# Layer 0's experts on routed tokens in tiles of 128 with weights loaded per tile, and the last graph's sort spread over later stages

## The chip, the cores and the metric

The kernel runs on one core of one Trainium2 chip. The metric is the device time of one execution in microseconds (us); with several executions it is their median. TensorE (PE) multiplies, VectorE (DVE) and ScalarE (ACT) work on rows, GpSimd (POOL) issues the indirect transfers (gathers and scatters), and the SyncE queue (SP) issues the plain ones. PEld is PE's weight load.

## The reference, cut to what matters

Two layers, each a graph step, a mixing step and an expert step on `x` of 3125 nodes by 256. The expert step of layer 0 and the graph inside layer 1's experts are what the change touches:

```python
def _L0_ffn_ref(x, router_w, router_b, W1, b1, W2, b2):
    B, K, D = (512, 16, 256); E = 32; H = int(D * 0.25)      # 32 experts, hidden 64
    xf = x.reshape(-1, D)
    idx = jnp.argmax(xf @ router_w.T + router_b, axis=-1)     # one expert per token
    h = jax.nn.relu(jnp.einsum('nd,ndh->nh', xf, W1[idx]) + b1[idx])
    return jax.nn.relu(jnp.einsum('nh,nhd->nd', h, W2[idx]) + b2[idx])
...
    xn = _layernorm(x, axis=-1)
    x = x + _L0_gnn_ref(xn, src, dst, edge_weight, ...) + _L0_mix_ref(xn[None], ...)[0]
    x = x + _L0_ffn_ref(_layernorm(x, axis=-1)[None], ...)[0]
    xn = _layernorm(x, axis=-1)
    x = x + _L1_gnn_ref(xn, edge_index, ...) + _L1_mix_ref(xn[None], ...)[0]
    x = x + _L1_ffn_ref(_layernorm(x, axis=-1)[None], ..., L1_ffn_edge_index)[0]   # 32768 edges, "the last graph"
```

## The kernel before, in words

Tokens stand in 25 tiles of 128 (`NT`, `P`). The kernel is a row of blocks, with a barrier of all engines between two blocks. The ones that matter here, in order: `normalize` with the tag n1 (layer norm, then each tile transposed into `xnT`); `route0` (logits of 32 experts, the chosen one as a one-hot row `hot`, transposed to `hotT`); `experts0`; `normalize` with the tag n2; `project1` (queries, keys and values of layer 1's graph; POOL scatters each tile's queries with two indirect transfers); `mix1` (layer 1's mixing: keys, then a loop that turns 25 tiles and adds up a context, a short fold, then a loop that adds 25 output tiles to `x`); then `attend_edges`, which opens with POOL's gathers of keys and values.

`experts0` computes every expert for every token. For each of 5 groups of 5 tiles it walks 16 chunks of 128 hidden columns, two experts to a chunk; `make_hidden` multiplies all 640 tokens of the group, adds a large negative number where the token has another expert (`off`, `sel`), and `add_output` adds the chunk's share to `p_o`. All weights are loaded once.

The last graph's 32768 edges are sorted by destination in the same block (class `Places`). They come in 20 ranks of 13 columns of 128 edges. For each rank SP loads a row of destinations, DVE makes a one-hot of it and counts (`rank_and_place`), PE looks up the base places (`fetch`, 26 small matmuls), DVE closes the rank, and POOL scatters the 13 columns (`scatter`, line 1212). 25 more scatters place the loops (line 1202). The sorted list is first read by layer 1's experts, at the end of the kernel. The order on each engine is the order of the code; nothing is scheduled by a planner.

Of the kernel before, what the change touches and what calls it, by code (L numbers as in the profile page):

```python
# [42 lines left out]
HI = 25  # L43
GE = 32768
GB = 13
QB = 4
GT = GB * QB * 5
PAD = NP - 1
# [13 lines left out]
def linker(eng, sem, base=0):  # L62
# [3 lines left out]
    def link(ins):  # L66
# [11 lines left out]
                                           "so_loops_sent", "a1_got0", "a1_got1", "a1_fetched"])  # L78
# [58 lines left out]
def normalize(nc, tag, S, xn, xnT):  # L137

    with ExitStack() as stack:
# [11 lines left out]
        with nc.Block() as block:  # L151

# [757 lines left out]
def layer0_graph(nc, io, S):  # L910

    with ExitStack() as stack:
# [4 lines left out]
        agg = c.sb("agg", [P, NT, D])  # L917
# [14 lines left out]
def layer0_experts(nc, io, S):  # L932

    with ExitStack() as stack:
        c = Scope(nc, stack, "e0")
        hot = c.sb("hot", [P, NT, NX])
        hotT = c.sb("hotT", [NX, NP])
        off = c.sb("off", [NX, NP], BF16)
        weights = (c.sb("w1", [128, KC, NX * HX]), c.sb("w2", [128, NC0, D]), c.sb("b1", [128, NC0]), c.sb("b2", [NX, D]))
        weights_in = c.sem("weights_in")  # L940
        route0(nc, io, S, hot, hotT, off, weights, weights_in)
        experts0(nc, io, S, hotT, off, weights, weights_in)


def route0(nc, io, S, hot, hotT, off, weights, weights_in):


    with ExitStack() as stack:
        c = Scope(nc, stack, "r0")
        rw = c.sb("rw", [128, KC, NX])  # L950
        rb = c.sb("rb", [1, NX])
        logits = c.sb("logits", [P, NT, NX])
        order = c.sb("order", [P, NX])
        top = c.sb("top", [P, NT])
        half = 512 // NX
        p_l = [c.ps(f"l{i}") for i in range(2)]
        p_t = [c.ps(f"t{i}") for i in range(2)]
        loaded, made, routed, dve, turned, copied = [
            c.sem(x) for x in ("loaded", "made", "routed", "dve", "turned", "copied")]
        with nc.Block() as block:  # L960

            @block.sync
            def _(sp):
                sp.dma_start(rw[:, :, :], io["L0_ffn_router_w"].rearrange("(k p) n -> p k n", p=128)).then_inc(loaded, 16)
                sp.dma_start(rb[:, :], io["L0_ffn_router_b"].rearrange("(a n) -> a n", a=1)).then_inc(loaded, 16)
                w1, w2, b1, b2 = weights
                sp.dma_start(w1[:, :, :], io["L0_ffn_W1"].rearrange("(k p) n -> p k n", p=128)).then_inc(weights_in, 16)
                sp.dma_start(w2[:, :, :], io["L0_ffn_W2"].rearrange("(c p) n -> p c n", p=128)).then_inc(weights_in, 16)
                sp.dma_start(b1[:, :], io["L0_ffn_b1"]).then_inc(weights_in, 16)
                sp.dma_start(b2[:, :], io["L0_ffn_b2"]).then_inc(weights_in, 16)  # L970

            @block.gpsimd
            def _(pool):

                pool.iota(order[:, :], [[-1, NX]], base=NX, channel_multiplier=0,
                          allow_small_or_imprecise_dtypes=True).then_inc(made, 1)

            @block.tensor
            def _(pe):
                pe.wait_ge(loaded, 32)  # L980
                for t in range(NT):
                    o = p_l[t // half][0:P, (t % half) * NX:(t % half + 1) * NX]
                    for k in range(KC):
                        pe.matmul(o, S.xnT[:, k, t * P:(t + 1) * P], rw[:, k, :], start=(k == 0), stop=False)
                    mm = pe.matmul(o, S.ones[0:1, 0:P], rb[0:1, :], start=False, stop=True)
                mm.then_inc(routed, 1)
                pe.wait_ge(dve, 7)
                for t in range(NT):
                    if t >= 2:
                        pe.wait_ge(copied, t - 1)  # L990
                    pe.transpose(p_t[t % 2][0:NX, 0:P], hot[:, t, :], S.ident[0:P, 0:P]).then_inc(turned, 1)

            @block.scalar
            def _(a):
                for t in range(NT):
                    a.wait_ge(turned, t + 1)
                    a.activation(hotT[:, t * P:(t + 1) * P], p_t[t % 2][0:NX, 0:P], ACT.Copy).then_inc(copied, 1)

            @block.vector
            def _(v):  # L1000
                link = linker(v, dve)
                v.wait_ge(routed, 1)
                v.wait_ge(made, 1)
# [12 lines left out]
                v.wait_ge(copied, NT)
                link(v.tensor_scalar(off[:, :], hotT[:, :], 1.0, BIG, ALU.subtract, ALU.mult))


def experts0(nc, io, S, hotT, off, weights, weights_in):  # L1020


    B = U * P
    CUT = ((0, 3 * P, 0), (3 * P, B, 512))
    with ExitStack() as stack:
        c = Scope(nc, stack, "f0")
        w1, w2, b1, b2 = weights
        sel = c.sb("sel", [NX, NC0, 2, HX], BF16)
        hot = c.sb("hot", [NX, B])
        hid = c.sb("hid", [128, 2, B])  # L1030
        p_h = [c.ps(f"h{i}", (128, 1024)) for i in range(2)]
        p_o = c.ps("o", (128, 1536))
        sort = Places(c, S)
        names = ("made", "hidden", "active", "staged", "done", "added")
        made, hidden, active, staged, done, added = [c.sem(x) for x in names]
        with nc.Block() as block:

            @block.sync
            def _(sp):
# [12 lines left out]
            def _(pe):
                pe.wait_ge(weights_in, 4 * 16)
# [65 lines left out]
class Places:  # L1119

# [1346 lines left out]
```

## Time and profile before

| | us |
|---|---|
| median of 3 runs | 3323.95 (3316.53 to 3331.23) |
| profiled execution, its time | 3316.74 |
| its span | 3314.8 |
| n1, route0 and experts0: first DVE instruction of n1 to first of n2 | 722.42 to 1283.91 |
| project1's query scatters on POOL, first to last start | 1344.21 to 1429.54 |
| last addition of mix1; first gather of attend_edges | 1567.04; 1568.42 |

Times in the table's last three lines are counted from the start of the span. "Busy" leaves out register and branch instructions; "issue" is idle time for which the profile shows no wait; PEclk is TensorE's granted clock, 1.00 being 2.4 GHz and 0.50 being 1.2 GHz.

### The profile page before, as it was taken

How to read it: one execution, taken by the hardware profiler on the slowest of the kernel's cores; microseconds unless marked ns; L12 is line 12 of the kernel's file. 1: busy time of each engine (PE TensorE's matmuls, PEld its weight loads, DVE VectorE, ACT ScalarE, POOL GpSimd, SP SyncE). 2: the span in 40 equal slices, each digit the busy share in tenths (PEclk: the TensorE clock that was granted, in tenths of full speed). 3: DMA queues.
4: the chain of work that ended last, by engine and by line, in shares of the span. 5: the costliest groups of instructions: out<-in, count | busy, mean ns of one | idle time of the engine just before them, and what ended most of it. 6: DMA issues, size and time to landing. Idle time of an engine off the chain costs nothing. (4 is left out here: it accounts for less than half of the span.)

```text
span 3314.8 us, 28723 instructions
## 1 busy us (share of the span) xinstructions
PE 1864.6 (56%) x7676; PEld 1276.2 (39%) x7676; DVE 1760.6 (53%) x3923; ACT 1059.6 (32%) x3079; POOL 1780.3 (54%) x1796
## 2 busy tenths in 40 slices
PE   5772566227999994979323233333107489980083
PEld 3332344125666662344222222222104267760062
DVE  6667686672433434111799999999824520000725
ACT  3443243201111111120576767767400023220021
POOL 3777467732766652410777777777360027777020
PEclk8775566556999996985555555555555579995586
DMA  7765356412110110410788888888530010010011
GB/s 248 241 203 185 119 193 204 158 36 73 43 42 31 42 31 10 145 60 13 246 272 283 270 282 273 281 271 276 173 100 7 0 50 9 9 10 9 1 51 39
DMA packets 159849, 413.54 MB, mean 125 GB/s; under 512 B 44607, under 2 KB 79185, under 8 KB 152383
## 3 DMA queue, kind: packets, MB, share of 16 engines
q0 software_dynamic: 94400, 235.12, 24.4%
q1 hardware_dynamic: 63149, 175.66, 14.3%
q10 hardware_dynamic: 2194, 1.59, 0.2%
q8 instruction: 37, 0.61, 0.1%
q14 instruction: 69, 0.57, 0.1%
HBM read 275.44 MB, written 146.94 MB: 127 GB/s over the span
## 5 line engine op out<-in xcount | busy, mean ns | idle before, releaser
L1601 POOL DMA_INDIRECT ae_kv<-s_keys_values,graph_src x416 | 399.8, 961 | 264.3 <-POOLq L1437 137.9
L341 POOL DMA_INDIRECT f_rows<-s_table,graph_src x416 | 423.1, 1017 | 213.8 <-issue 109.1
L1658 ACT ACTIVATE ae_kv<-ae_kv,ae_arg 128x64 f32<-128x64 f32 x1664 | 402.6, 333 | 1.7
L1212 POOL DMA_INDIRECT s_sorted<-f_z_record,f_z_place_i x260 | 278.0, 1069 | 152.4 <-issue 95.8
L1616 PE MATMUL ae_p_t<-ae_types_bf,ae_pick 52*64 52x512 bf16 x104 | 65.6, 631 | 458.8 <-ACT ae_hotT L1643 453.6
L2030 POOL DMA_INDIRECT a_ring<-s_gat,a_ring_i x281 | 267.1, 951 | 97.9 <-issue 83.7
L682 DVE SCALAR_TENSOR_TENSOR f_sums<-f_sums,graph_keep,f_rows 128x256 f32<-128x256 f32 x416 | 202.0, 486 | 165.4 <-ACT f_rows L530 154.3
L1606 POOL DMA_INDIRECT ae_pair<-s_queries,graph_pair_row x208 | 200.9, 966 | 63.4 <-issue 63.4
L1630 PE MATMUL ae_p_r<-ae_rel,ae_hotT 64*128 64x64 f32 x832 | 190.7, 421 | 76.4 <-ACT ae_hotT L1645 76.4
L1630 PEld LDWEIGHTS ae_p_r<-ae_rel,ae_hotT 64*128 64x128 f32 x832 | 181.1, 327 | 102.2 <-ACT ae_hotT L1645 101.7
L1063 PE MATMUL f_p_h<-sort_xnT,e_w 128*128 x640 | 215.6, 460 | 7.4 <-POOL f_sel L1047 7.4
L530 ACT ACTIVATE f_rows<-f_rows,sort_w 128x256 f32<-128x256 f32 x416 | 174.6, 497 | 125.1 <-DMA f_rows<-s_table,graph_src 125.1
L2068 DVE COPY f_values<-a_ring 128x384 f32 (+2 forms) x18 | 12.2, 677 | 360.8 <-DMA a_ring<-s_gat,a_ring_i 360.8
L1616 PEld LDWEIGHTS ae_p_t<-ae_types_bf,ae_pick 52*64 52x64 bf16 x104 | 12.8, 124 | 492.3 <-ACT ae_hotT L1643 480.4
L2282 PE MATMUL a_p_hidden<-f_xnT,a_w 128*128 x640 | 188.1, 440 | 24.7 <-DVE a_b_parts L117 24.7
L1098 ACT ACTIVATE f_hid<-f_p_h,e_b 128x384 f32<-128x384 f32 (+1 forms) x160 | 75.7, 525 | 381.7 <-PE f_p_h L1065 381.7
L1072 PE MATMUL f_p_o<-e_w,f_hid 128*128 128x256 f32 x800 | 192.7, 389 | 0.0
L2296 PE MATMUL a_p_out<-a_w,a_hid 128*128 128x256 f32 x800 | 186.2, 382 | 0.3 <-ACT a_hid L2326 0.3
L1738 DVE SCALAR_TENSOR_TENSOR ae_sums<-ae_sums,graph_keep,ae_kv 128x256 f32<-128x256 f32 x364 | 177.5, 488 | 13.0
L2296 PEld LDWEIGHTS a_p_out<-a_w,a_hid 128*128 128x128 f32 x800 | 150.3, 190 | 24.2 <-issue 4.0
L1072 PEld LDWEIGHTS f_p_o<-e_w,f_hid 128*128 128x128 f32 x800 | 145.8, 190 | 25.8
L2282 PEld LDWEIGHTS a_p_hidden<-f_xnT,a_w 128*128 128x128 f32 x640 | 123.8, 194 | 77.3 <-issue 27.8
(571 smaller groups left out, 3735.9 us busy)
## 6 DMA issues: line engine op xcount, KB each, us to landing
s_sums<-f_sums SPq DMA_DIRECT2D x104, 512.0 KB, 2.9
s_sums<-ae_sums SPq DMA_DIRECT2D x52, 1024.0 KB, 5.4
f_z_row<-in_edge_row SPq DMA_DIRECT2D x20, 832.0 KB, 4.2
s_queries<-in_x SPq DMA_DIRECT2D x3, 3200.0 KB, 13.9
f_rows<-s_table,graph_src POOLq DMA_INDIRECT x416, 3.0
ae_kv<-s_keys_values,graph_src POOLq DMA_INDIRECT x416, 4.4
a_ring<-s_gat,a_ring_i POOLq DMA_INDIRECT x281, 2.4
s_sorted<-f_z_record,f_z_place_i POOLq DMA_INDIRECT x260, 2.2
```

What stands on the lines that cost most here:

```text
L341: pool.indirect_dma_start(out=rows[:, n % WR, j, :], out_offset=None, in_=io["table"], in_offset=bass.IndirectOffsetOnAxis(ap=S.src[:, t:t ...
L682: step(v.scalar_tensor_tensor(sums[:, n % WR, j, :], before, S.keep[:, t:t + 1], rows[:, n % WR, j, :], ALU.mult, ALU.add))
L1063: pe.matmul(o, w1[:, k, ch * 128:(ch + 1) * 128], S.xnT[:, k, bass.ds(n0 + lo, hi - lo)], start=(k == 0), stop=False)
L1072: mm = pe.matmul(p_o[0:P, u * D:(u + 1) * D], hid[:, ch % 2, u * P:(u + 1) * P], w2[:, ch, :], start=False, stop=(ch == NC0 - 1), skip_gro ...
L1212: pool.indirect_dma_start(out=io["sorted"], out_offset=bass.IndirectOffsetOnAxis(ap=self.place_i[:, i, j:j + 1], axis=0), in_=self.record[ ...
L1601: pool.indirect_dma_start(out=kv[:, n % AR, j, :], out_offset=None, in_=io["keys_values"], in_offset=bass.IndirectOffsetOnAxis(ap=S.src[:, ...
L1606: pool.indirect_dma_start(out=pair[:, n % AR, j, :], out_offset=None, in_=io["queries"].rearrange("(r two) d -> r (two d)", two=2), in_off ...
L1630: mm = pe.matmul(p_r[n % 2][:, j * HD:(j + 1) * HD], hotT[:, n % 2, j * P:(j + 1) * P], rel[:, :], start=True, stop=True)
L1658: ins = a.activation(part, part, ACT.Copy, scale=arg[:, n % 2, h, j + 1:j + 2])
L2030: pool.indirect_dma_start(out=ring[:, i, j, :], out_offset=None, in_=io["gat"], in_offset=bass.IndirectOffsetOnAxis(ap=ring_i[:, i, j:j + ...
L2282: mm = pe.matmul(p_hidden[ch % 2][:, at:at + hi - lo], w1[:, k, ch * 128:(ch + 1) * 128], S.xnT[:, k, bass.ds(t0 * P + lo, hi - lo)], star ...
L2296: mm = pe.matmul(p_out[0:P, u * D:(u + 1) * D], hid[:, ch % 2, u * P:(u + 1) * P], w2[:, ch, :], start=False, stop=(ch % NCH1 == NCH1 - 1) ...
```

## The change

1. The blocks n1, `route0` and `experts0` become one block, `layer0_experts`. Each token gets a slot in a list grouped by expert, each expert's part rounded up to whole tiles of 128; that is at most 56 tiles (`ET`). SP fills the list `slots` in DRAM with zeros (14 stores of 512 KB), DVE works out the slots and each tile's expert, POOL scatters the 25 tiles of tokens into `slots`.
2. The tile loop: PE transposes a tile, multiplies it by its expert's two 64-column weights and then by the 65 rows of the second weights (the bias is the 65th), ACT takes both results, stores of four tiles go to `outs`. SP reads the expert's number from memory into a register and issues two weight loads per tile, eight tiles ahead (`EW`). At the end POOL gathers the 25 tiles back and DVE adds them to `x`.
3. The sort is spread: 3 ranks on DVE before the tile loop and 5 between its tiles, 2 in `project1`, 5 in `mix1`'s turning loop and 5 in its output loop. POOL's scatters of ranks 0 to 5 stand in `layer0_experts`, 6 and 7 in n2, 8 and 9 in `project1`, 10 to 19 in `mix1`. POOL no longer waits for a rank's own scatters to land.
4. `agg` and `xnT` share memory for the whole kernel; the weights are laid out per expert by the host.

The diff, cut:

```diff
+ET = (NP + NX * (P - 1)) // P
+EW = 8
+NB = GT // GB
+EARLY_RANKS = 3
+MID_RANKS = 8
+MID_SCATTERS = 6
+RANK_EVERY = 11
...
+def layer0_experts(nc, io, S, sort):
...
+                def load_weights(i):
+                    if i >= EW:
+                        sp.wait_ge(out_made, i - EW + 1)
+                    e = sp.value_load(expert_i[0:1, i:i + 1], min_val=0, max_val=NX - 1)
+                    sp.dma_start(w1[:, i % EW, :], io["L0_ffn_W1"][bass.ds(e, 1), :, :].rearrange("a p n -> p (a n)")
+                                 ).then_inc(w_in[i % EW], 16)
+                    sp.dma_start(w2[:, i % EW, :], io["L0_ffn_W2"][bass.ds(e, 1), :, :].rearrange("a p n -> p (a n)")
+                                 ).then_inc(w_in[i % EW], 16)
...
+                sp.wait_ge(scattered, 16 * NT)
+                for g in range(3):
+                    load_rows(g)
+                for i in range(EW, ET):
+                    load_weights(i)
+                    if i % 4 == 0 and 3 <= i // 4 + 1 < EG:
+                        load_rows(i // 4 + 1)
+                    if i in ROW_AT:
+                        sort.load_row(sp, io, ROW_AT[i])
...
+                pool.wait_ge(zeroed, 16 * EG)
+                pool.wait_ge(placed, 1)
+                for t in range(NT):
+                    pool.indirect_dma_start(
+                        out=io["slots"], out_offset=bass.IndirectOffsetOnAxis(ap=slot[:, t:t + 1], axis=0),
+                        in_=xn[:, t, :], in_offset=None, bounds_check=ET * P - 1, oob_is_err=False).then_inc(scattered, 16)
+                for n in range(MID_SCATTERS):
+                    sort.scatter(pool, io, n)
+                for i in range(2):
+                    pool.wait_ge(y_out[i], 16 * (EG // 2))
+                for t in range(NT):
+                    pool.indirect_dma_start(
+                        out=back[:, t, :], out_offset=None, in_=io["outs"],
+                        in_offset=bass.IndirectOffsetOnAxis(ap=slot[:, t:t + 1], axis=0),
+                    ).then_inc(fetched[t // U], 16)
...
+                for i in range(ET + 2):
+                    if i < ET:
+                        turn_rows(i)
+                    if 1 <= i <= ET:
+                        make_hidden(i - 1)
+                    if i >= 2:
+                        make_out(i - 2)
+                    n, at = EARLY_RANKS + i // RANK_EVERY, i % RANK_EVERY
+                    if n < MID_RANKS and at == 3:
+                        sort.fetch(pe, n, p_g)
...
+    def scatter(self, pool, io, n):
+
+        pool.wait_ge(self.ready, n + 1)
+        if n >= 2:
+            pool.wait_ge(self.sent[n % 2], 16 * GB * (n // 2))
+        for j in range(GB):
+            pool.indirect_dma_start(
+                out=io["sorted"], out_offset=bass.IndirectOffsetOnAxis(ap=self.place_i[:, n, j:j + 1], axis=0),
+                in_=self.record[:, n, j, :], in_offset=None,
+                bounds_check=GN - 1, oob_is_err=False).then_inc(self.sent[n % 2], 16)
...
+        RANKS = {4: MID_RANKS, 14: MID_RANKS + 1}
+                    if t - 6 in RANKS:
+                        sort.scatter(pool, io, RANKS[t - 6])
+                    if t - 3 in RANKS:
+                        sort.fetch(pe, RANKS[t - 3], p_g)
+                    if t in RANKS:
+                        sort.rank(v, S, RANKS[t], p_g)
...
+    FIRST = MID_RANKS + 2
+    TURN_RANKS = {5 * i + 2: FIRST + i for i in range(5)}
+    ADD_RANKS = {5 * i + 3: FIRST + 5 + i for i in range(5)}
+            @block.gpsimd
+            def _(pool):
+                for n in range(FIRST, NB):
+                    sort.scatter(pool, io, n)
+                sort.all_sent(pool)
+                for n in TURN_RANKS.values():
+                    sort.rank(v, S, n, p_g0)
+                    if t in ADD_RANKS:
+                        sort.rank(v, S, ADD_RANKS[t], p_g1)
```

POOL's queue before, from the block of experts0 to project1: the 20 ranks are a loop of two, all in one block (`f_z_record` holds a rank's records, `p_qk` a tile of queries; `so_sent` counts landed scatters).

```order
L1202 DMA s_sorted<-f_z_loop_rec,sort_loop_i 35968x2 x24
L1207 UNCONDITIONAL_BRANCH
L1207 ISA
L1212 DMA s_sorted<-f_z_record,f_z_place_i 35968x2 [waits f0_z_ready]
L1212 DMA s_sorted<-f_z_record,f_z_place_i 35968x2 x12
L1216 ISA
L1209 REGISTER_ALU [waits all_so_sent0]
```

POOL's queue in the changed kernel, at the end of project1 and the start of mix1 (the last three tiles' query scatters, the barrier, then ranks 10, 11, 12 of ten).

```order
L1528 DMA s_queries<-p_qk,graph_query_row 6402x256
L1497 UNCONDITIONAL_BRANCH [waits all_q1_scattered3,all_q1_scattered2,all_q1_scattered4,all_q1_scattered1,all_q1_scattered0]
L1627 UNCONDITIONAL_BRANCH [waits barrier_Pool_Activation_PE_DVE_SP_gather]
L1360 DMA s_sorted<-sort_z_record,sort_z_place_i 35968x2 [waits all_so_sent0,all_z_ready]
L1360 DMA s_sorted<-sort_z_record,sort_z_place_i 35968x2 x12
L1360 DMA s_sorted<-sort_z_record,sort_z_place_i 35968x2 [waits all_so_sent1,all_z_ready]
L1360 DMA s_sorted<-sort_z_record,sort_z_place_i 35968x2 x12
```

What moved: half of the sort's scatters now stand in mix1, where POOL had nothing before.

SP's queue in the changed kernel, in the tile loop: one register load from `expert_i`, then the two weight loads, with a load of four tiles of `rows` between.

```order
L1009 DMA e_rows<-s_slots 128x4x256 [waits all_e0_scattered]
L1009 DMA e_rows<-s_slots 128x4x256 x2
L1014 TENSOR_LOAD e_expert_i [waits e0_out_made]
L1014 ISA x2
L1015 ISA
L1015 DMA e_w<-in_L_ffn_W 128x129
L1017 ISA
L1017 DMA e_w<-in_L_ffn_W 65x256
L1009 DMA e_rows<-s_slots 128x4x256 [waits e0_x_turned]
```

The register load is new on SP: before, no engine's queue had one.

DVE's queue in the changed kernel, in the tile loop: a rank's pieces (lines 1305 to 1328) stand between the copies of transposed tiles (line 1225).

```order
L1305 TENSOR_SCALAR sort_z_row_lo<-sort_z_row 128x1664 [waits all_z_rows_in0]
L1225 COPY e_xT<-e_p_b 128x256 [waits e0_hidden,e0_x_turned,all_z_step]
L1310 CAST sort_z_parts<-sort_counts 128x325
L1311 TENSOR_TENSOR sort_z_parts<-sort_counts,sort_z_parts 128x325 [waits all_z_step]
L1312 TENSOR_SCALAR sort_z_hotT<-sort_z_row_lo,all_row 128x1664
L1225 COPY e_xT<-e_p_b 128x256 [waits e0_hidden,e0_x_turned]
L1318 SCALAR_TENSOR_TENSOR sort_z_junk,sort_z_rank<-sort_z_row,sort_rdstf,sort_below 128x128 x3
L1225 COPY e_xT<-e_p_b 128x256 [waits e0_hidden,e0_x_turned,all_z_step]
```

A rank is no longer one run of DVE work there, but seven pieces in eleven tiles.

## Rows read from the trace of the kernel before

**Rows 1.** Busy times by stretch: stretch, length, engines' busy us, PEclk, DMA share, GB/s

```profile
20.00:40.00 20.00, 20.00 (x112) 17.23 (x111) 16.53 (x62) 12.42 (x40) 0.00 (x0) 1.00 0.35 113
750.00:788.00 38.00, 38.00 (x150) 34.84 (x150) 0.00 (x0) 0.00 (x0) 0.00 (x0) 0.51 0.32 111
820.00:1265.00 445.00, 441.08 (x2147) 295.35 (x2146) 168.69 (x742) 74.79 (x158) 289.52 (x271) 0.98 0.11 35
1284.00:1321.00 37.00, 16.02 (x50) 7.21 (x50) 28.68 (x84) 9.39 (x25) 0.00 (x0) 0.50 0.00 0
1345.00:1425.00 80.00, 80.00 (x230) 35.17 (x229) 9.76 (x23) 13.75 (x23) 44.75 (x47) 1.00 0.41 142
1490.00:1565.00 75.00, 75.00 (x144) 40.02 (x144) 10.11 (x24) 0.00 (x0) 0.00 (x0) 0.50 0.00 0
```

**Rows 2.** Timeline: start, length, engine, line, operation [idle before]; the stage's two ends

```profile
722.42 12.22 DVE L156 BATCH_NORM_STATS2 n_stats<-all_x  x25 [0.61 <-PEq L926]
...
1283.91 0.43 DVE L156 BATCH_NORM_STATS2 n_stats<-all_x  x1 [16.84 <-PEq L104]
```

**Rows 3.** Groups of 700 to 1310 us: busy us, mean ns, idle before

```profile
L1212 POOL DMA_INDIRECT s_sorted<-f_z_record,f_z_place_i x260 | 278.0, 1069 | 152.4 <-issue 95.8 <-DVEq L1193 56.7
```

**Rows 4.** Timeline of the front's table loop, one tile, and DVE's groups of five

```profile
25.43 0.38 PE L354 MATMUL f_p_b<-all_ident,f_rows 128*128 128x128 f32 x2
...
25.65 1.03 PE L363 MATMUL f_p_o<-f_wg,sort_xnT 128*128 128x256 f32 x4
...
26.23 1.72 DVE L592 BATCH_NORM_STATS2 f_stats<-all_x 128x6 f32<-128x256 f32 x5
...
26.51 0.38 PE L354 MATMUL f_p_b<-all_ident,f_rows 128*128 128x128 f32 x2
```

**Rows 5.** Timeline of route0: one DVE step over 128x800

```profile
790.36 0.99 DVE L1009 TENSOR_TENSOR e_hot<-r_logits,r_top 128x800 f32<-128x800 f32 x1
```

**Rows 6.** Timeline of one rank: PE's fetch, DVE's rank, POOL's scatters beside it

```profile
871.74 0.92 PEld L1162 LDWEIGHTS f_p_z_g<-f_z_parts,f_z_hotT 128*128 128x128 bf16 x26
...
872.90 0.50 DVE L1185 TENSOR_TENSOR f_z_picked<-f_p_z_g,sort_hot_hi 128x325 f32<-128x325 f32 x1 [12.58 <-PE f_p_z_g L1162]
...
874.87 1.08 DVE L1173 TENSOR_SCALAR f_z_row_lo<-f_z_row 128x1664 int32<-128x1664 int32 x1 [0.25 <-DVE f_z_place_i L1192]
875.41 1.40 POOL L1212 DMA_INDIRECT s_sorted<-f_z_record,f_z_place_i  x1 [0.30 <-issue]
...
877.11 1.73 POOL L1212 DMA_INDIRECT s_sorted<-f_z_record,f_z_place_i  x1 [0.31 <-issue]
...
881.45 0.08 DVE L1180 DVE_READ_ACCUMULATOR f_z_junk<-f_z_row,sort_rdstf,sort_below 128x1 f32 x1
```

**Rows 7.** DMA issues: KB each, median us from issue to landing

```profile
s_sums<-f_sums SPq DMA_DIRECT2D x104, 512.0 KB, 2.9
...
f_rows<-s_table,graph_src POOLq DMA_INDIRECT x416, 3.0
...
s_sorted<-f_z_record,f_z_place_i POOLq DMA_INDIRECT x260, 2.2
```

**Rows 8.** Timeline: SP's time for one issue, a short one and the longest

```profile
749.89 6.74 SPq L969 DMA_DIRECT2D e_b<-in_L_ffn_b  x1
...
1322.39 0.34 SPq L1342 DMA_DIRECT2D p_bias<-in_L_gnn_bq  x1
```

**Rows 9.** Timeline: POOL's query scatters of project1, tiles 10 and 24

```profile
1379.83 0.98 POOL L1364 DMA_INDIRECT s_queries<-p_qk,graph_query_row  x1 [1.84 <-ACT p_qk L1399]
...
1429.54 0.98 POOL L1364 DMA_INDIRECT s_queries<-p_qk,graph_query_row  x1 [0.30 <-issue]
```

**Rows 10.** Timeline: mix1's turning ready, context, last addition, next block's first gather

```profile
1461.66 0.17 DVE L1519 MEMSET x_ctx<- 128x128 f32 x1
...
1567.04 0.42 DVE L1531 TENSOR_TENSOR all_x<-all_x,x_p_k 128x256 f32<-128x256 f32 x1 [2.73 <-PE x_p_k L1490]
...
1568.42 0.99 POOL L1601 DMA_INDIRECT ae_kv<-s_keys_values,graph_src  x1 [137.90 <-POOLq L1437]
```

More of the change, by code:

```diff
@@ L945, in route0 @@
-def route0(nc, io, S, hot, hotT, off, weights, weights_in):
-    with ExitStack() as stack:
-        c = Scope(nc, stack, "r0")
+        xn = c.sb("xn", [P, NT, D])
+        stats = c.sb("stats", [P, NT, 6])
+        mean, diff, var, std, rstd = [c.sb(x, [P, NT]) for x in ("mean", "diff", "var", "std", "rstd")]
         rw = c.sb("rw", [128, KC, NX])
         rb = c.sb("rb", [1, NX])
-        logits = c.sb("logits", [P, NT, NX])
         order = c.sb("order", [P, NX])
[L954 to L959, printed above, removed]
+        best = c.sb("best", [P, NT])
@@ new lines, in layer0_experts @@
+        hot = c.sb("hot", [P, NX, NT])
+        upto = c.sb("upto", [P, NX, NT])
+        fresh = c.sb("fresh", [P, NX, NT])
+        many, tiles, ends, start, base = [c.sb(x, [P, NX]) for x in ("many", "tiles", "ends", "start", "base")]
+        tiles_i = c.sb("tiles_i", [P, NX], I32)
+        slotf, slot = c.sb("slotf", [P, NT]), c.sb("slot", [P, NT], I32)
+        expert, expert_i = c.sb("expert", [1, ET]), c.sb("expert_i", [1, ET], I32)
+        rows = c.sb("rows", [128, 3, 4, D])
+        zero = rows.rearrange("p g j d -> p g (j d)")[:, 0, :]
@@ L972, in _ @@
+                for n in range(max(ROW_AT.values()) + 1, MID_RANKS + 2):
+                    sort.load_row(sp, io, n)
+                sort.pad_stored(sp)
             @block.gpsimd
@@ L983, in _ @@
-                    for k in range(KC):
[L984 to L991, printed above, removed]
+                    turn(t)
@@ new lines, in make_hidden @@
+                def make_hidden(i):
+                    pe.wait_ge(w_in[i % EW], 32 * (i // EW + 1))
+                    pe.wait_ge(x_copied, i + 1)
+                    if i >= 2:
+                        pe.wait_ge(active, i - 1)
+                    for k in range(KC):
+                        mm = pe.matmul(p_h[i % 2][0:HX, 0:P], w1[:, i % EW, k * HX:(k + 1) * HX], xT[:, i % 3, k, :],
+                                       start=(k == 0), stop=(k == KC - 1))
+                    mm.then_inc(hidden, 1)
@@ L999, in _ @@
+                for i in range(ET):
+                    activate(i)
+                    if i >= 1:
+                        take_out(i - 1)
+                take_out(ET - 1)
             @block.vector
```

485 lines of the change are left out of this document (289 added, 196 removed).

## The prediction, made blind

> **What bounds the kernel now.** I read the busy times by stretch first [rows 1]. In experts0 (820 to 1265 us) PE is busy 441 of 445 us at a granted clock of 0.98, DVE 169, ACT 75: PE is the bound, at its full 2.4 GHz. The reader is to see in the same view that the later stretches differ: project1 (1345 to 1425) is PE-bound at 1.00, mix1's output loop (1490 to 1565) is PE-bound at 0.50, and POOL is idle in n2 and in mix1. The timeline gives the two ends of what is replaced: n1, route0 and experts0 take 1283.9 - 722.4 = 561.5 us [rows 2]. POOL's 260 scatters of the sort cost 278 us of busy time and lie in the shadow of PE there [rows 3]. So two questions decide: how long the new block is, and what POOL's scatters cost where they have no such shadow.
>
> **The new block, on the clock of the old trace** (start 722.4).
> - Statistics: DVE's groups of five take 1.72 us [rows 4], 25 tiles 8.6, then about 2.8 for mean, variance and root and 1.3 to the first transposed tile, both read off as small chains of 0.2 us steps: 735.
> - Turning and routing: route0's 25 tiles take 38.0 us at 0.51 [rows 1], 1.52 each. The turning of a tile now stands between them. In the front it is 0.22 us at full clock (25.65 - 25.43, [rows 4]), 0.44 at half. 25 x 1.96 = 49: 784. At full clock the whole would be 25 us; below I keep half, as route0 itself ran at it with PE never idle.
> - Slots: some five wide steps of 0.99 us [rows 5], a scan over the same 800 elements, and about fifteen small ones of 0.2 to 0.4: about 10 us, 794. The zero stores (14 of 512 KB) and the 25 loop scatters started 60 us before and are hidden; without that cover the scatters alone would cost 25 x 1.3 = 32 us.
> - Scattering 25 tiles: POOL's undisturbed issue takes 0.98 + 0.30 = 1.28 us [rows 9], 32 us: 826.5; landing 3.0 [rows 7]; first rows in (2.9) and turned: 834. DVE's three early ranks (26 us) and the first eight weight pairs fit under this.
> - The tile loop, 56 tiles. In the front a tile of two transposes and 4 x 256 columns takes 26.51 - 25.43 = 1.08 us at clock 1.00 [rows 4]. The new tile has two transposes and 4 x 128 + 2 x 256 columns, the same 1024. At full clock that is 1.08, at half 2.18. Which clock? No row shows this mix, and the two PE-bound loops nearest in form disagree: front 1.00, mix1's output 0.50 [rows 1]. I take half, narrowly: mix1's output loop mixes partly filled operands with full ones, as this one does (64 columns, 65 rows), while the front's are 128 by 128 throughout; but experts0, with some of 32 rows, ran at 0.98. Five fetches of 0.92 us at full clock [rows 6], 1.8 at half, add 0.15 a tile: 2.33. 56 x 2.33 = 130.5: 964.5.
> - DVE in it: a copy (0.42) per tile and a rank per eleven. A rank is (874.87 - 0.25) - 872.90 = 1.7 us for the close and 881.53 - 874.87 = 6.7 for the rest, 8.4 to 8.6 [rows 6]; that makes 1.2 us a tile, hidden under 2.33; at full clock it would show.
> - SP in it: two issues of 0.34 us or more [rows 8] and a register load that no row shows. Lower bound 0.9 us a tile; upper bound a round trip like a small transfer's landing, 2.2 [rows 7], so 3.1. I take about 2, hidden.
> - Last store 4 us, 25 gathers 32.5, landing and last addition 4.5, barrier and clearing 4: 1009.5. POOL's ranks 0 to 5 (78 scatters, 107 us from 826.5, to 933) are hidden under the loop.
> The block gives 1283.9 - 1009.5 = **-274 us**.
>
> **The sort where it stands now.** A scatter beside DVE's ranks costs more: mean 1.07 busy [rows 3] plus 0.30, 1.37 us; the rows show 1.40 and 1.73 us of busy time where a 128x1664 DVE step runs beside it [rows 6]. "SBUF — State Buffer" of the Trainium skill, section "Who interferes with whom", says that some DVE forms hold a port pair that GpSimd needs, and the second to come fully blocks. If every such step blocked POOL for its whole length (1.08 + 0.33 + 1.08 a rank), mix1 would be some 11 us longer than by the mean; the trace shows about half of that, and the sum goes by the mean.
> - n2: 26 scatters, 33 to 36 us, under a block of 37 us [rows 1]. Nothing; if it ran over, a few us.
> - project1: POOL is the later engine there. DVE holds rank 8 after tile 4 until PE's fetch behind tile 7, then closes; PE waits for one value copy, about 3.3 us. After tile 10's query scatters (1379.8 + 2.6) POOL had 49 us to go before [rows 9]; now 28 x 1.28 + 26 x 1.37 = 71.5. Rank 9's stall is hidden under POOL's backlog. 3.3 + 71.5 - 48.2 = **+27 us**.
> - mix1: rank 10 starts on DVE at 1461.8 [rows 10] and is ready 8.6 later, 1470.4. From then POOL has 130 scatters x 1.37 = 178 us, to 1648.4; landing 2.2 and the barrier 1.2: attend_edges' first gather at 1651.8 instead of 1568.4 [rows 10], **+83 us**. DVE and PE are late too, but less: five ranks in a row (5 x 8.6) end at 1505, so the output loop, 25 tiles at its old pace of 75 us for 24 [rows 1], with five fetches of 1.8 and the last rank's rest in it, has its last addition near 1602. Rank 19 is ready by then, while POOL is still at rank 17 or 18. Bounds: undisturbed 1.28, 167 us, +72; every scatter at 1.73 + 0.30 would be the other end, 264 us, which only one scatter in thirteen shows; I put the upper end at 1.73 a scatter in all, +130.
>
> Sum: -274 + 27 + 83 = -164. On the profiled execution's own 3316.7 (2 us around its span of 3314.8) that is 3153; the median of the runs stands 7.2 higher, 3324, so **3160 us**.
>
> **Rivals.**
> 1. *The tile loop at full clock.* For it: front and project1. The loop is then about 1.45 us a tile (DVE's pieces stand in PE's way), 81 us, and ends at 915; POOL's ranks, until 933, hold the gathers. Gain 35 more: 3125. With routing at full clock too, 3100. The skill's "TensorE: Matmul & The Clock Gate", Part 1, says that the default state is throttled and activity releases it; by that rule a loop that keeps PE busy runs like this rival. Against it stand 75 us of mix1 with PE never idle at 0.50, and PE's waits for DVE's pieces.
> 2. *SP sets the pace.* 48 pairs x 3.1 + 8 for its other loads from 829.5, so the loop ends at 992: 27 more, 3187. Nothing in the trace of before speaks against it, as it has no register load.
> 3. *POOL slower in mix1* (1.73 a scatter): 47 more, 3207.
> 4. *The sort stays hidden*, as if POOL had slack: 3160 - 110 = 3050. The counts speak against it: 130 x 1.28 = 167 us is more than mix1's 130 us.
> 5. *Slower than before:* SP's queue backs up and each weight pair blocks it for as long as the issue at 749.89 did, 6.74 us [rows 8]. 48 x 6.74 = 324 us, loop end 1153, +189: 3349. It decides from 5.6 us a tile on (130.5 + 164 + 17 over 56); at 5.3 nothing is gained. Against it: that issue stood behind 4 MB, a weight pair is 132 KB.
>
> **How the numbers follow.** Forecast 0.42, rival 1 0.27, rival 2 0.12, rival 3 0.09, rival 4 0.03, rival 5 0.04, the rest 0.03. 0.5% is 17 us, about what a measurement of this kernel can tell from no change. All cases but rival 5 and a part of the rest are faster by more: faster 0.94, same 0.02, slower 0.04. The range reaches from routing at full clock to above POOL's upper end: 3100 to 3215. The likeliest case's own range, from the bounds of the scatter's price and of the ten small steps, is 3145 to 3180.
>
> **What would show it.** In the changed profile: first DVE step of n2 near 1010 (right from 1000 to 1020); granted clock near 0.50 in the tile loop and a tile's spacing of 2.2 to 2.4 us, ended by PE and not by a wait for `w_in`; POOL's 78 scatters over before the stores land. Project1 about 27 us longer, with POOL's last query scatter as its end. In mix1 POOL busy without a break from rank 10 on, 130 scatters in about 178 us, and DVE's last addition some 45 us before the first gather of attend_edges. The prediction is wrong if SP waits stand ahead of each tile's hidden matmul, if the clock is 1.00 in the loop, or if mix1 ends with DVE.

## The result and the profile after

The changed kernel takes 3184.66 us (median of 4 runs, 3175.23 to 3188.52), the kernel before 3324.24 us (4 runs): ratio 0.9576, 95% interval 0.9547 to 0.9606. The forecast was 3160 us, range 3100 to 3215, 0.94 for faster. The profiled execution has a span of 3186.8 us against 3314.8, so 128.0 us went; I had written 164. Cut at the same instructions in both traces, the difference falls into these stages (the last column is the prediction's; all in us):

| stage | before | after | change | predicted |
|---|---|---|---|---|
| start of the span to first DVE step of n1 / of the new block | 722.4 | 728.4 | +6.0 | 0 |
| from there to n2 | 561.5 | 313.5 | -248.0 | -274 |
| n2 to the first query scatter | 60.3 | 59.2 | -1.1 | 0 |
| first to last query scatter (project1) | 85.3 | 110.9 | +25.6 | +27 |
| last query scatter to mix1's ranks | 32.1 | 34.3 | +2.2 | 0 |
| mix1's ranks to attend_edges' first gather | 106.8 | 192.2 | +85.4 | +83 |
| from there to the end | 1746.4 | 1748.3 | +1.9 | 0 |

n2, project1 and mix1 came out within 3 us of what was written. Most of the miss (26 of 36 us) is in the new block; 6 more are in the front, ahead of the new block. The block's milestones, from the timeline of the changed kernel (start, length, engine, line, operation; POOL's first and last scatter into `slots`, PE's first and last tile, the first gather, n2):

```profile
728.37 8.27 DVE L1174 BATCH_NORM_STATS2 e_stats<-all_x 128x6 f32<-128x256 f32 x25 [0.30 <-PEq L941]
...
787.17 0.46 DVE L1191 TENSOR_REDUCE e_best<-e_p_b 128x9 f32<-128x288 f32 x1 [10.83 <-PE e_p_b L1082]
...
800.00 2.13 POOL L1053 DMA_INDIRECT s_slots<-e_xn,e_slot  x1 [35.77 <-DVEq L1212]
...
835.18 0.99 POOL L1053 DMA_INDIRECT s_slots<-e_xn,e_slot  x1 [0.30 <-issue]
...
844.29 1.12 PE L1103 MATMUL e_p_b<-all_ident,e_rows 128*128 128x128 f32 x4 [15.91 <-DMA e_rows<-s_slots]
...
993.51 2.08 PE L1121 MATMUL e_p_b<-e_w,e_hid 65*128 65x256 f32 x4
...
999.72 0.99 POOL L1061 DMA_INDIRECT graph_agg<-s_outs,e_slot  x1 [58.88 <-DMA s_outs<-e_made_y]
...
1041.88 12.25 DVE L171 BATCH_NORM_STATS2 n_stats<-all_x  x25 [6.20 <-PEq L114]
```

Counted from the block's start (722.4 in the prediction, 728.4 here): routed 58.8 (predicted 61.6), slots placed 71.6 (71.6), scattered 107.8 (104.1), loop start 115.9 (111.6), loop end 267.2 (242.1), n2 313.5 (287.1). So 25 us of the miss arise up to the loop's end, 21 of them in the loop: 151.3 us instead of 130.5.

Busy times of the changed kernel by stretch, the columns as in [rows 1] (PE, PEld, DVE, ACT and POOL in this order): routing, the tile loop twice, project1, and mix1's turning and output loops.

```profile
740.00:765.00 25.00, 25.00 (x108) 23.37 (x108) 7.58 (x24) 5.76 (x15) 18.75 (x19) 0.50 0.70 265
850.00:880.00 30.00, 30.00 (x117) 19.53 (x118) 12.60 (x48) 8.22 (x22) 22.99 (x24) 0.50 0.58 166
930.00:960.00 30.00, 30.00 (x116) 19.37 (x115) 12.48 (x47) 8.21 (x22) 8.71 (x8) 0.50 0.61 176
1095.00:1212.00 117.00, 91.93 (x302) 40.40 (x300) 26.38 (x97) 14.94 (x25) 75.66 (x75) 0.89 0.38 125
1290.00:1392.00 102.00, 86.12 (x286) 47.04 (x286) 52.69 (x214) 0.00 (x0) 79.45 (x75) 0.50 0.11 35
```

PE is busy without a gap in the loop at a granted clock of 0.50: the bound and the clock are as forecast. From the timeline, SP's issues ahead of the loop, where nothing holds them up, and one tile on PE (first multiplication, second, transposes, next tile's first), and one of the five fetches with the row behind it:

```profile
805.45 0.40 SPq L1017 DMA_DIRECT2D e_w<-in_L_ffn_W  x1
806.82 0.36 SPq L1015 DMA_DIRECT2D e_w<-in_L_ffn_W  x1
807.36 0.37 SPq L1017 DMA_DIRECT2D e_w<-in_L_ffn_W  x1
808.71 0.35 SPq L1015 DMA_DIRECT2D e_w<-in_L_ffn_W  x1
...
874.25 1.12 PE L1113 MATMUL e_p_b<-e_xT,e_w 128*64 128x128 f32 x4
875.30 1.22 PE L1121 MATMUL e_p_b<-e_w,e_hid 65*128 65x256 f32 x2
876.32 0.63 PE L1103 MATMUL e_p_b<-all_ident,e_rows 128*128 128x128 f32 x2
876.88 1.12 PE L1113 MATMUL e_p_b<-e_xT,e_w 128*64 128x128 f32 x4
...
881.57 0.90 PE L1298 MATMUL e_p_z_g<-sort_z_parts,sort_z_hotT 128*128 128x25 bf16 x26
882.31 0.67 PE L1103 MATMUL e_p_b<-all_ident,e_rows 128*128 128x128 f32 x2
```

A tile takes 876.88 - 874.25 = 2.63 us without a fetch, where I had 2.18. A fetch takes 882.31 - 881.57 = 0.74 us, where I had 1.8 (0.15 a tile). SP unhindered needs 808.71 - 806.82 = 1.89 us a tile, of which 806.82 - 805.45 - 0.40 = 0.97 are the register load: hidden under 2.63, "about 2" was right. The waits between 850 and 990 us (waiting engine, output and line, released by: us, times, longest) name for PE's weight loads only `issue`, and no wait for `e_w` is among them:

```profile
PEld e_p_b L1113 <- issue: 17.2, 52, 0.3
PEld e_p_b L1121 <- issue: 17.2, 52, 0.3
```

In mix1 POOL works without a break: 130 scatters from 1255.8 to 1434.0, 178.2 us, 1.371 each; I had written 178 and 1.37. The view of one tile's instructions gives their shortest, median and longest in ns, and the timeline the ends of the stage on DVE and POOL:

```profile
L1360 POOL DMA_INDIRECT s_sorted<-sort_z_record,sort_z_place_i x130: 983/985/1772, 1255.8 to 1433.1; - x130
```

```profile
1255.15 1.03 DVE L1305 TENSOR_SCALAR sort_z_row_lo<-sort_z_row 128x1664 int32<-128x1664 int32 x1
...
1256.99 1.08 DVE L1312 TENSOR_SCALAR sort_z_hotT<-sort_z_row_lo,all_row 128x1664 bf16<-128x1664 int32 x1
...
1257.33 1.59 POOL L1360 DMA_INDIRECT s_sorted<-sort_z_record,sort_z_place_i  x1 [0.30 <-issue]
...
1384.60 0.42 DVE L1719 TENSOR_TENSOR all_x<-all_x,x_p_k 128x256 f32<-128x256 f32 x1
...
1438.55 0.99 POOL L1791 DMA_INDIRECT ae_kv<-s_keys_values,graph_src  x1 [4.50 <-POOLq L1610]
```

DVE's last addition stands 54 us before the first gather ([rows 10] answer to both). The scatter beside the 1.08 us step takes 1.59 instead of 0.98 us, 0.6 more. It starts when 1256.99 + 1.08 - 1257.33 = 0.74 us of the step are left, so it is held for nearly all of what is left and not for the whole step. This agrees with the sentence quoted from the Trainium skill ("SBUF — State Buffer", "Who interferes with whom"), that the second to come fully blocks. What was too high is the bound that I had drawn from it, with both wide steps counted in full; the mean was the right price.

### The profile page after: what moved, and what is told of

It reads as the page before. It is cut to its first block and busy times, and to the rows that moved or that the text cites. A ratio compares the mean times of both kernels' runs of the same rounds, so it can differ in the third digit from the quotient of the medians.

```text
span 3186.8 us, 25796 instructions
## 1 busy us (share of the span) xinstructions
PE 1576.2 (49%) x6453; PEld 1086.7 (34%) x6453; DVE 1790.8 (56%) x3968; ACT 1021.1 (32%) x3006; POOL 1830.3 (57%) x1848
## 5 line engine op out<-in xcount | busy, mean ns | idle before, releaser
L1791 POOL DMA_INDIRECT ae_kv<-s_keys_values,graph_src x416 | 400.7, 963 | 131.0 <-issue 111.6
L1360 POOL DMA_INDIRECT s_sorted<-sort_z_record,sort_z_place_i x260 | 272.2, 1047 | 131.5 <-issue 77.4
L545 ACT ACTIVATE f_rows<-f_rows,edge_w 128x256 f32<-128x256 f32 x416 | 175.2, 496 | 134.5 <-DMA f_rows<-s_table,graph_src 134.5
L2516 ACT ACTIVATE a_hid<-a_p_hidden,a_b 128x384 f32<-128x384 f32 (+1 forms) x160 | 75.6, 524 | 219.3 <-PE a_p_hidden L2472 219.2
L1888 DVE TENSOR_TENSOR ae_kv<-ae_p_k,ae_pair 128x2048 f32<-128x2048 f32 x52 | 119.2, 2292 | 1.8
L1891 DVE TENSOR_REDUCE ae_score<-ae_kv 128x32 f32<-128x2048 f32 x52 | 119.0, 2288 | 1.8
L1833 ACT ACTIVATE ae_hotT<-ae_p_t,ae_minus_row 64x512 f32<-64x512 f32 x104 | 70.2, 675 | 155.0 <-PE ae_p_t L1806 155.0
```

What stands on the lines that cost most here:

```text
L545: ins = a.activation(row, row, ACT.Copy, scale=S.w[:, t:t + 1])
L1360: pool.indirect_dma_start(out=io["sorted"], out_offset=bass.IndirectOffsetOnAxis(ap=self.place_i[:, n, j:j + 1], axis=0), in_=self.record[ ...
L1791: pool.indirect_dma_start(out=kv[:, n % AR, j, :], out_offset=None, in_=io["keys_values"], in_offset=bass.IndirectOffsetOnAxis(ap=S.src[:, ...
```

## The experiments

Eleven runs were made; one of them is the changed kernel once more. Ratios are to the kernel before, with the 95% interval; "changed" is 0.9576.

| run | median us | ratio | block | project1 | mix1 | rest |
|---|---|---|---|---|---|---|
| before | 3324.24 | 1 | 561.5 | 85.3 | 106.8 | 1746.4 |
| changed | 3184.66 | 0.958 | 313.5 | 110.9 | 192.2 | 1748.3 |
| scatters late | 3129.57 | 0.944 (0.941, 0.948) | 294.2 | 113.3 | 139.3 | 1761.4 |
| full operands | 3150.55 | 0.949 (0.948, 0.951) | 277.3 | 113.3 | 192.1 | 1745.8 |
| fixed expert | 3180.52 | 0.958 (0.956, 0.959) | 310.4 | 113.4 | 192.0 | 1745.8 |
| sort in block | 3277.85 | 0.986 (0.983, 0.989) | 524.3 | 85.3 | 107.2 | 1747.5 |
| one load | 3129.76 | 0.942 (0.940, 0.944) | 255.9 | 113.3 | 192.1 | 1747.0 |
| all edits | 3060.24 | 0.922 (0.919, 0.924) | 244.8 | 97.1 | 139.6 | 1762.9 |
| wide only | 3150.84 | 0.948 (0.946, 0.951) | 276.8 | 110.8 | 192.1 | 1749.4 |
| project clear | 3126.69 | 0.943 (0.940, 0.945) | 296.7 | 97.0 | 139.6 | 1761.9 |
| rebalanced | 3041.40 | 0.917 (0.915, 0.918) | 244.5 | 97.0 | 140.0 | 1747.5 |
| changed again | 3163.18 | 0.954 (0.952, 0.956) | 292.4 | 113.4 | 192.1 | 1744.8 |
| no one-row | 3162.22 | one run | 297.7 | 110.8 | 191.8 | 1745.5 |

The last four columns are lengths in the profiled execution, cut as in the first table.

**1. Scatters late.**

```diff
+LATE = 11
+MIX_SCATTERS = range(10, LATE)
...
+FINISH_SCATTERS = range(12, 18)
...
-                for n in range(FIRST, NB):
+                for n in MIX_SCATTERS:
                     sort.scatter(pool, io, n)
...
+                for n in FINISH_SCATTERS:
+                    S.sort.scatter(pool, io, n)
```

> Edit: POOL's scatters of ranks 11 to 19 (117 of the 130 in mix1) leave mix1; rank 11 goes behind attend_edges' last gather, 12 to 17 into the block that finishes the graph, 18 and 19 into the last normalize. DVE's and PE's work in mix1 stays. My theory (mix1 ends with POOL's backlog of scatters, which is idle in those later stages): mix1 then ends with DVE's last addition at 1384.6 us on the changed kernel's clock, attend_edges' first gather comes at about 1386.5 instead of 1438.6, 52 us earlier, later stages keep their length: time 3133 us. Rival (POOL's work only moves its delay, or later stages have no room): 3170 to 3190. Second rival (the ranks on DVE and PE set mix1's end in truth): less than 10 us gained, DVE's last addition within 3 us of the first gather already.

Mix1 is 192.2 - 139.3 = 52.9 us shorter. POOL's backlog was mix1's end. The late stages are 13 us longer. POOL's 26 scatters of the last normalize start where this row of the run stands:

```profile
2443.39 0.98 POOL L1369 DMA_INDIRECT s_sorted<-all_z_late_record,all_z_late_place  x1 [29.99 <-SPq L166]
```

They end at 2476.6, 8.5 us behind that stage's last copy of a transposed tile (2468.1). The block's 19 us less were no part of the edit (see 7). So the time, 3 us from the theory's 3133, is so near by luck: 19 us came in elsewhere and 13 went.

**2. Fixed expert, and the sort in one block.** Two runs on the new block: without SP's register load, and with ranks 8 to 19 of the sort behind the tile loop, so that the whole sort is in the block.

```diff
-                    e = sp.value_load(expert_i[0:1, i:i + 1], min_val=0, max_val=NX - 1)
+                    e = i % NX
```

> Edit: SP takes the expert of tile i as i modulo 32, a constant, with no register load; the output is then not the reference's, the amount of work is the same. Theory (PE is the bound of the tile loop, SP is hidden): 2.63 us a tile as before, 0 to 3 us gained, 3182 to 3188 us. Rival (SP's register load holds the loop up somewhere): each of the 48 later tiles about 1 us shorter, 3135 to 3150 us.

The loop keeps its 2.63 us a tile and PE its 130.00 of 130.00 us busy; 4 us of the median are within the spread of the runs. SP did not pace the loop.

```diff
+                for n in range(MID_SCATTERS, NB):
+                    sort.scatter(pool, io, n)
```

> Edit: the new experts alone, with the whole sort kept in their block: ranks 6 and 7 are scattered before the gathers, ranks 8 to 19 on DVE, PE and POOL behind the tile loop; n2, project1 and mix1 as in the kernel before. Theory (POOL's serial scatters set whatever stage they stand in): 156 scatters of 1.3 us behind the gathers, block end at about 1239 instead of 1042, +197; project1 back by 28, mix1 by 86: net +83, 3268 us. Rival (spreading costs as much as it hides, since POOL's total work is the same): 3185 us, no difference.

The lines shown are POOL's, behind its gathers, with `MID_SCATTERS` at 8. The new experts alone are worth 1.4% only; block 524.3 - 313.5 = 211 us longer, 14 more than the 197 I wrote; project1 and mix1 back at the lengths of before. The sort's new places are thus worth 93 us, though POOL issues the same number of scatters.

**3. Full operands.** The disputed choice of the prediction was the clock.

```diff
-                        mm = pe.matmul(p_h[i % 2][0:HX, 0:P], w1[:, i % EW, k * HX:(k + 1) * HX], xT[:, i % 3, k, :],
+                        mm = pe.matmul(p_h[i % 2][:, 0:P], w1[:, i % EW, k * HX:(k + 2) * HX], xT[:, i % 3, k, :],
```

> Edit: in the tile loop the first weights are taken 128 columns wide instead of 64 (the upper 64 result rows are not used) and the second ones 128 rows deep instead of 65 (zeros below), with the same number of streamed columns; seven tiles of weights ahead instead of eight for room. If partly filled operands are what keeps the clock at 0.50 there (the choice I made in the prediction): the loop runs at 1.00 and about 1.45 us a tile instead of 2.63, ends near 926 instead of 996, POOL's scatters end at 941 and the gathers start there: 55 to 60 us gained, 3127 us. Rival (the form of the operands does not matter, and the clock stays low for the stops between matmuls or the history before): 0.50, 2.63 us a tile, 3185 us.

Half right. The granted clock is 0.95 from 845 to 870 us and 0.75, 0.89 and 0.88 in the three stretches of 30 us behind it, and a tile takes 853.51 - 852.41 = 1.10 us, less than the 1.45 that I expected; but 34 us came, not 58, and against the changed kernel's second occasion (7), whose loop was faster, it is 13. PE's rows of this kernel show the next bound:

```profile
852.41 0.38 PE L1110 MATMUL e_p_b<-all_ident,e_rows 128*128 128x128 f32 x2
852.62 0.61 PE L1120 MATMUL e_p_b<-e_xT,e_w 128*128 128x128 f32 x4
853.07 0.60 PE L1128 MATMUL e_p_b<-e_w,e_hid 128*128 128x256 f32 x2
853.51 0.38 PE L1110 MATMUL e_p_b<-all_ident,e_rows 128*128 128x128 f32 x2
...
867.32 0.87 PE L1120 MATMUL e_p_b<-e_xT,e_w 128*128 128x128 f32 x4 [2.97 <-DMA e_w<-in_L_ffn_W]
867.99 1.06 PE L1128 MATMUL e_p_b<-e_w,e_hid 128*128 128x256 f32 x2
868.84 0.64 PE L1110 MATMUL e_p_b<-all_ident,e_rows 128*128 128x128 f32 x2
869.27 1.06 PE L1120 MATMUL e_p_b<-e_xT,e_w 128*128 128x128 f32 x4
870.12 1.06 PE L1128 MATMUL e_p_b<-e_w,e_hid 128*128 128x256 f32 x2
```

Weights come late: SP's 1.9 us a tile and row loads between are more than PE's 1.1, and after such a gap the clock is at 0.50 again. There a tile of full operands takes 870.97 - 868.84 = 2.13 us (its next row starts at 870.97), about twice 1.10, and not the 2.63 of the changed kernel.

**4. Wide only.**

> Edit: of the two operands only the first is filled (128 columns of first weights instead of 64); the second multiplication keeps its 65 rows. If that alone lifts the granted clock to 1.00: about 3150 us as with both. If the 65 rows keep it down: 2.63 us a tile at 0.50, 3185 us. In between (the clock goes up and down): 3160 to 3175. I take the second, as a half-filled multiplication of 512 columns stays in each tile.

The edit is the one of the diff above without the 128 rows of the second weights. My expectation was wrong: 3150.84 us, as with both, and this kernel's rows at 1.00 keep the short tile with 65 rows:

```profile
860.29 0.38 PE L1106 MATMUL e_p_b<-all_ident,e_rows 128*128 128x128 f32 x2
860.51 0.61 PE L1116 MATMUL e_p_b<-e_xT,e_w 128*128 128x128 f32 x4
860.96 0.60 PE L1124 MATMUL e_p_b<-e_w,e_hid 65*128 65x256 f32 x2
861.39 0.38 PE L1106 MATMUL e_p_b<-all_ident,e_rows 128*128 128x128 f32 x2
```

So it is the 64 columns of the first weights that lengthen the tile, and not the 65 rows of the second.

**5. One load.**

```diff
-                    sp.dma_start(w1[:, i % EW, :], io["L0_ffn_W1"][bass.ds(e, 1), :, :].rearrange("a p n -> p (a n)")
-                    sp.dma_start(w2[:, i % EW, :], io["L0_ffn_W2"][bass.ds(e, 1), :, :].rearrange("a p n -> p (a n)")
+                    sp.dma_start(w12[:, i % EW, :], io["L0_ffn_W12"][bass.ds(e, 1), :, :].rearrange("a p n -> p (a n)")
```

> Edit: the full operands of the run before, and both weights of an expert packed into one array (129 and 256 columns, zeros below row 65), so that SP issues one load a tile instead of two beside its register load; eight tiles ahead. With full operands and two loads the loop ran at 2.0 us a tile, with waits for the weights, while SP's own pace was 1.9 to 2.1 us a tile. Theory (SP's pace, register load and issues, had become the bound there): SP now needs about 1.4 to 1.5 us a tile, PE 1.1 to 1.3, the loop lasts 80 to 90 us instead of 116, POOL's rank scatters end at about 941 and the gathers start there: 3127 us. Rival (the weights' bytes, more of them now, 197 KB a tile, bound it): the loop stays at 2 us or more a tile, 3150 us or more.

As expected: the loop lasts 83 us (846.2 to 929.3), PEclk 1.00 from 870 to 930, and the time is 3129.76 us. With half as many issues and more bytes it is faster, so issues were the bound in experiment 3. This kernel also loads eight tiles ahead and that one seven; but SP waited there for a free buffer for only 6.3 us between 850 and 955 us, so the room was not what held it.

**6. Project clear, all edits, rebalanced.**

> Edit: mix1's scatters of ranks 11 to 19 late, as in the first run, and POOL's scatters of ranks 8 and 9 moved out of project1 to the start of mix1. DVE's and PE's share of the ranks stays in project1. Theory (project1 ends with POOL, whose queue holds the 26 scatters behind the queries; mix1 has room for them before rank 10): project1's last query scatter comes 110.9 - (85.3 + 2 x 3.3) = 19 us earlier, mix1 stays at DVE's length: 3129.6 - 19 = 3110 us. Rival (PE's stalls behind the two ranks are what lengthens project1): no more than 5 us gained, 3125 us.

```diff
-                    if t - 6 in RANKS:
-                        sort.scatter(pool, io, RANKS[t - 6])
```

Project1 is 113.3 - 97.0 = 16 us shorter than in experiment 1 (expected 19). What remains over before is 11.7 us, for two ranks that I had put at 3.3 each. PE's rows show where it goes (the fetch, and the starts of the next two tiles):

```profile
1101.68 0.82 PE L1305 MATMUL p_p_z_g<-sort_z_parts,sort_z_hotT 128*128 128x25 bf16 x26
1104.92 3.75 PE L1559 MATMUL p_p_qk<-p_w,n_xnT 128*128 128x512 f32 x4 [2.42 <-DVE graph_agg L1587]
...
1110.96 1.98 PE L1559 MATMUL p_p_qk<-p_w,n_xnT 128*128 128x512 f32 x4
```

Fetch and wait take 1104.92 - 1101.68 = 3.24 us, as written. Then the granted clock is at 0.50 for 6.8 us, and the tile takes 1110.96 - 1104.92 = 6.04 us instead of 3.50. The half clock behind the wait is what I had left out. The median fell by 3 us only, and its runs spread over 23 us, more than the edit is worth. The profiled one, 3112.80 us with a mean granted clock of 0.627, has the tile loop at 1.00 at first (7); the other three stand at 3125 to 3136 us and 0.621. They may be runs with the loop at 0.50 throughout, which no profile of them shows. The stage's length is what decides, and it speaks for POOL's queue.

> Edit: everything that the runs pointed to. Full operands and one load a tile; POOL scatters ranks 0 to 4 in the block of layer 0's experts, 5 and 6 in n2, none in project1, 7 to 10 in mix1, 11 in attend_edges behind its last gather, 12 to 17 in the block that finishes the graph, 18 and 19 in the last normalize. Theory (POOL's scatters cost only where the stage has no other bound): the gathers of the experts start near 932 instead of 1000, project1 is 19 us shorter, mix1 52: 3184.7 - 67 - 19 - 52 = 3046 us. Rival (the gains share a cause and do not add): 3090 us or more.

3060.24 us, 14 short: block and mix1 add up as expected, project1 gives 14 us instead of 19, and the late scatters cost 15 us.

> Edit: the kernel with all edits, only the places of the late scatters changed: mix1 takes ranks 7 to 13 (7 instead of 4), attend_edges 14, the finishing block 15 to 18 (4 instead of 6), the last normalize 19 (1 instead of 2). In the kernel with all edits 104 scatters there took 164 us (1.58 us each beside DVE) and ran 12 us past the last normalize's DVE work. Theory: mix1's 91 scatters (about 125 us) end before its DVE work does, the late ones end in time, 12 to 15 us gained: 3046 us. Rival (mix1's POOL and DVE slow each other, and mix1 grows by as much): 3060 us, no difference.

3041.40 us, 4.3% below the changed kernel (ratio 0.957 of 0.9165 to 0.9576). The late stages are back at 1747.5, mix1 takes three more ranks for 0.4 us. (The 1.58 us a scatter in the expectation is misread: the 164 us hold 30 in which POOL waits for the next block, as the row under experiment 1 shows. In motion the late scatters take 1.30 us each.)

**7. Changed again, and no one-row.**

> The changed kernel itself, unchanged, profiled once more. Two of the runs with late scatters had the same tile loop, unedited, at a granted clock of 1.00 for its first 30 us or so and at 0.50 afterwards, while the changed kernel's first profile has 0.50 throughout. If the start of the loop is open to either clock from one execution to the next, this profile may show some tiles at 1.43 us; if the clock is fixed by the program, 2.63 us from the first tile on and a block of 313 us again. Time 3175 to 3190 us by either.

The same program, 21 us faster, and the difference is in the tile loop: 292.4 instead of 313.5 us for the block. Its view by stretch, and PE's rows at the loop's start and where the clock fell:

```profile
845.00:870.00 25.00, 22.93 (x172) 16.03 (x171) 19.20 (x84) 11.19 (x30) 19.52 (x19) 1.00 0.77 220
880.00:960.00 80.00, 80.00 (x317) 51.68 (x315) 34.83 (x137) 22.03 (x59) 45.52 (x45) 0.50 0.66 190
```

```profile
839.96 1.12 PE L1103 MATMUL e_p_b<-all_ident,e_rows 128*128 128x128 f32 x4 [14.51 <-DMA e_rows<-s_slots]
...
846.98 0.65 PE L1113 MATMUL e_p_b<-e_xT,e_w 128*64 128x128 f32 x4
...
864.69 0.38 PE L1103 MATMUL e_p_b<-all_ident,e_rows 128*128 128x128 f32 x2
865.01 0.65 PE L1113 MATMUL e_p_b<-e_xT,e_w 128*64 128x128 f32 x4
865.59 0.70 PE L1121 MATMUL e_p_b<-e_w,e_hid 65*128 65x256 f32 x2
866.13 0.38 PE L1103 MATMUL e_p_b<-all_ident,e_rows 128*128 128x128 f32 x2
867.95 0.65 PE L1113 MATMUL e_p_b<-e_xT,e_w 128*64 128x128 f32 x4 [1.44 <-DMA e_w<-in_L_ffn_W]
...
878.02 1.12 PE L1113 MATMUL e_p_b<-e_xT,e_w 128*64 128x128 f32 x4 [1.54 <-DMA e_w<-in_L_ffn_W]
```

A tile at 1.00 takes 866.13 - 864.69 = 1.44 us, and some wait for SP even then. Of seven profiles with this unedited PE loop four (scatters late, project clear, changed again, no one-row) have it at 1.00 from the third tile on for 25 to 35 us, until weights come late and PE stops; three (changed, fixed expert, sort in block) never. Once it has fallen, the clock of this loop stays at 0.50 to the loop's end, while with 128 columns (experiment 3) it comes back to 1.00.

> Edit: the changed kernel with the one-row bias multiplication left out of mix1's output loop, so that the output lacks that bias; only 128 by 128 operands are left there. It is for the rows, not for the time, since mix1 ends with POOL. The reason that I gave for half clock in the tile loop was this loop's likeness to it. If a partly filled operand is what costs there too: four 128x256 multiplications take 1.7 us at granted clock 0.50 or 0.86 us at 1.00, and the loop's PEclk leaves 0.50 for a part of it. Rival (the form does not matter in this loop): four still take 2.0 us at 0.50, and only the 1.15 us of the bias is gone from each tile. Time 3160 to 3190 us by either.

```profile
1308.40 1.97 PE L1673 MATMUL x_p_k<-x_fold,n_xnT 128*128 128x256 f32 x8
```

Eight multiplications take 1.97 us, so that four take less than 1.0, and PEclk is 0.73 to 0.83 in the stretches of 15 us from 1275 to 1335; with the bias row in it PEclk is 0.50 in all twelve other profiles, and four take 2.0 us. DVE's last addition comes 116.1 instead of 138.3 us behind the start of mix1's ranks. The form of the operands bears on this loop as on the tile loop. The clock is higher here although PE does less (it is busy for 9.9 of the 15 us from 1275 on).

## Why the prediction was right or wrong

The time lies inside the stated range, but outside the 3145 to 3180 us that I gave the forecast's own case, and two of the signs failed: n2 starts at 1041.9 us (1000 to 1020 was written), and the tiles follow each other at 2.63 us (2.2 to 2.4). That the second occasion's 3163.18 us lies 3 us from the forecast is luck: its loop mixes tiles of 1.44 and of 2.63 us, where the sum has one price of 2.18.

- **The bound, and PE at half clock in the loop:** right in the profiled execution, though no property of the program: experiment 7 shows both. Rival 1 is thus a part of the truth: its 1.45 us a tile is measured (1.44), but only for 25 to 35 us in four of seven profiles. That partly filled operands go with the half clock is right for the 64 columns and wrong for the 65 rows (experiments 3 and 4).
- **The price of a tile, 2.18 us, and of a fetch, 1.8 us:** the step that failed. A tile without a fetch takes 2.63 us, 0.45 more than the term; over 56 tiles that is 25 us, the largest part of the miss. The five fetches give 5 of them back, at 0.74 us each, so that the loop is 151.3 us long instead of 130.5. I doubled the front's 1.08 us [rows 4], and the front's operands are all 128 by 128. Experiments 3 and 4 show that this doubling is right for such operands (1.10 and 2.13) and wrong for this tile, where the 64 columns make it 1.44 and 2.63. I doubled the fetch too, and it does not double: 0.66 us at 1.00 (changed again), 0.74 at 0.50. A nearer row was at hand for the tile: mix1's output loop [rows 1], 24 tiles of six 256-column multiplications in 75 us at 0.50, is 75 / (24 x 1536) = 2.03 ns a column, and 1280 columns at that are 2.60 us. That it comes so near is in part luck, as its partly filled operand is another one, of one row.
- **25 scatters at the undisturbed 1.28 us:** too low by 3.7 us. They took 36.2 us, 1.45 each: the first takes 2.13 us beside a DVE step of 2.01 us that still belongs to the slots, and DVE's early ranks stand beside the others, as I had written myself; the price of the sort's other scatters (1.37) was to be used here too.
- **Statistics, routing, slots:** 71.6 us, exact, as a sum of two errors of 3 us.
- **SP hidden, rival 2:** right, hidden at 2.63 us a tile (experiment 2). The rival becomes true where PE is faster: in experiment 3 SP sets the pace. Its sum does not come out as written: 829.5 + 48 x 3.1 + 8 is 986, not 992, and the time 3182.
- **POOL's ranks hidden in the loop, n2 free:** right; the last rank scatter there starts at 939.84, 60 us before the gathers, and n2 is 1 us shorter.
- **Project1 +27, POOL as its end:** right (25.6), and in its parts: 3.2 us for PE's stop at the first rank, the other 22.4 POOL's backlog, where I had 3.3 and 23.3. What it left out is the half clock behind such a stop (experiment 6). In the changed kernel's profile the clock does not fall behind the first rank; in the profiles where it does the stage is 113.3 or 113.4 us long instead of 110.8 or 110.9 (the table above).
- **Mix1 +83, rivals 3 and 4:** right: 130 x 1.371 us; DVE's and PE's ranks would have cost 33 us, POOL's backlog 53 more.
- **Rival 5:** no issue of SP in the loop took over 0.83 us.
- **Front +6, rest +1.9:** not in the edit; the first stage's length ranges from 722.4 to 733.0 us over the profiles.

## What to carry to other kernels

Price a loop at low clock from a row that ran at low clock with operands of the same form, not by doubling a row at full clock. Where an in-order queue holds the same work wherever it stands, price each place by what bounds the stage there: the sort cost 93 us less spread out than in one block, and 130 scatters were still worth 53 us more in stages with an idle POOL. When a bound is lifted, compute the pace of the next queue first (SP's 1.9 us under PE's 2.63).

## What the hardware showed that I had not expected

- Filling the first weights from 64 to 128 columns, with half of the results thrown away, takes a tile from 1.44 to 1.10 us at 1.00 and from 2.63 to 2.13 at 0.50, and the transposes beside them, whose form did not change, from 876.88 - 876.32 = 0.56 to 869.27 - 868.84 = 0.43 at 0.50. By what mechanism stays open.
- One program shows the loop at 1.2 GHz from its first tile in one execution and at 2.4 GHz for 35 us in another, both after 15 us without work for PE. "TensorE: Matmul & The Clock Gate" of the Trainium skill, Part 1, has activity release the throttle. The profile of "changed again" agrees, at 1.00 from its third tile on; the one of "changed" doesn't, with PE busy for 140 us without a gap at 0.50.
- The changed kernel had medians of 3184.7 and 3163.2 us on two occasions, 0.7% apart, which is the size of that difference in its loop.
